# Three PSUM slots of two banks in place of two slots of four, in a pairwise field-product kernel

### What is the reference?

```python
# r_x: (2048, 32, 64), W: (496, 64, 64)
PAIRS = np.array(list(itertools.combinations(range(32), 2)))
xi, xj = x[:, PAIRS[:, 0]], x[:, PAIRS[:, 1]]
out = jnp.einsum('bpe,pfe->bpf', xi, W) * xj      # (2048, 496, 64)
```

### What was edited?

The eight PSUM banks are divided anew: three slots of two banks for products (one bank for each field of the couple) and two banks for turned fields alone. A couple is cut into pieces that each fit one bank per field, so a tile has 39 steps in place of 23, and no VectorE instruction has more than 1,024 products (2,048 before). The turns of the next tile follow steps 21, 25, 29 and 33, four couples each, and wait only for ScalarE to have emptied their bank.

```diff
--- before.py
+++ after.py
@@ -12,7 +12,7 @@
 M = N // 2
 PAIRS = N * (N - 1) // 2
 BANK = 512 // E
-HALF = 2 * BANK
+SLOTS = 3
 LOOP = PAIRS // 2
 START = 28
 BATCH = 4
@@ -42,24 +42,20 @@
 W_CHUNKS = [[0], [1], [2], [3], [4], [5], [6, 7], [8, 9], [10, 11, 12, 13, 14, 15]]
 W_CHUNK_OF = {m: c for c, couples in enumerate(W_CHUNKS) for m in couples}
 
-def split(n, own):
-
-    return [n] if n + own <= BANK else [n // 2, n // 2]
-
-
 
 
 STEPS = []
 for _m in range(M - 2):
-    _q = aligned(_m)
-    if _q + 1 > HALF:
-        _a = 8 if _q - 8 < HALF else (_q + 2) // 4 * 2
-        STEPS += [[(_m, 0, _a, False)], [(_m, _a, _q - _a, True)]]
-    else:
-        STEPS.append([(_m, 0, _q, True)])
+    _a, _q = 0, aligned(_m)
+    while _q - _a >= BANK:
+
+        _n = -(-(_q - _a + 1) // -(-(_q - _a + 1) // BANK))
+        STEPS.append([(_m, _a, _n, False)])
+        _a += _n
+    STEPS.append([(_m, _a, _q - _a, True)])
 STEPS.append([(M - 2, 0, aligned(M - 2), True), (M - 1, 0, 0, True)])
 NSTEP = len(STEPS)
-assert NSTEP % 2 == 1
+assert NSTEP % SLOTS == 0 and all(sum(p[2] + p[3] for p in s) <= BANK for s in STEPS)
 
 
 STORES = [[0], [1], [2], [3], [4], [5], [6], [7], [8, 9], [10, 11], [12, 13, 14, 15]]
@@ -73,9 +69,7 @@
               4: [(10, False), (0, True)], 6: [(1, True)], 7: [(2, True)], 8: [(3, True)], 10: [(4, True)]}
 
 
-FLIPS = {14: (0, 1), 20: (2, 3)}
-assert all(len(split(*p[2:])) == 1 for k in FLIPS for p in STEPS[k])
-assert all(sum(p[2] + p[3] for p in s) <= BANK for s in STEPS if len(s) > 1)
+FLIPS = {21: 0, 25: 1, 29: 2, 33: 3}
 
 
 def place(pair):
@@ -105,7 +99,8 @@
         staging = sb("staging", [P, LOOP * E])
         ident = sb("ident", [P, P])
 
-        products = [ctx.enter_context(nc.psum_tensor(f"products{k}", [P, 2, 2, BANK * E], F32)) for k in range(2)]
+        products = [ctx.enter_context(nc.psum_tensor(f"products{k}", [P, 2, BANK * E], F32)) for k in range(SLOTS)]
+        turned = [ctx.enter_context(nc.psum_tensor(f"turned{k}", [P, BANK * E], F32)) for k in range(2)]
 
         w_in = [sem(f"w_in{c}") for c in range(len(W_CHUNKS))]
         x_in = [sem(f"x_in{k}") for k in range(2)]
@@ -127,10 +122,6 @@
                 tile(2 * i + 2, i + 1, 0, False, False)
             tile(TILES - 1, TILES // 2 - 1, 1, False, True)
 
-        def flip_bank(b, slot):
-
-            return products[slot][:, 1, b % 2, :]
-
         @block.sync
         def _(sp):
             sp.dma_start(x_sb[0][:, :], x_rows[0:P, :]).then_inc(x_in[0], 16)
@@ -162,52 +153,48 @@
 
         @block.scalar
         def _(act):
-            def copy_left(t, buf, b, bank):
+            def copy_left(t, buf, b):
                 act.wait_ge(flipped, t * BATCHES + b + 1)
                 nc.scalar.copy(left[buf][:, b * BATCH:(b + 1) * BATCH, :].rearrange("p m b -> p (m b)"),
-                               bank).then_inc(left_set, 1)
-
+                               turned[b % 2][:, :]).then_inc(left_set, 1)
 
             for b in range(BATCHES):
-                copy_left(0, 0, b, products[1][:, b // 2, b % 2, :])
+                copy_left(0, 0, b)
 
             def tile(t, turn, buf, first, last):
                 if last:
                     return
-                for k, batches in FLIPS.items():
-                    for b in batches:
-                        copy_left(t + 1, 1 - buf, b, flip_bank(b, (buf + k) % 2))
+                for b in FLIPS.values():
+                    copy_left(t + 1, 1 - buf, b)
 
             each_tile(act, tile)
 
         @block.tensor
         def _(pe):
-            def flip(buf, b, bank):
+            def flip(t, buf, b, later=True):
+                if b >= 2 or later:
+
+                    pe.wait_ge(left_set, t * BATCHES + b - 1)
                 for c in range(BATCH):
                     m = b * BATCH + c
-                    done = nc.tensor.transpose(bank[:, c * P:(c + 1) * P], x_sb[buf][:, 2 * m * E:(2 * m + 2) * E],
-                                               ident[:])
+                    done = nc.tensor.transpose(turned[b % 2][:, c * P:(c + 1) * P],
+                                               x_sb[buf][:, 2 * m * E:(2 * m + 2) * E], ident[:])
                 done.then_inc(flipped, 1)
 
             pe.wait_ge(ident_set, 1)
             pe.wait_ge(x_in[0], 16)
-            for b in range(BATCHES):
-                flip(0, b, products[1][:, b // 2, b % 2, :])
+            flip(0, 0, 0, later=False)
+            flip(0, 0, 1, later=False)
+            flip(0, 0, 2, later=False)
+            flip(0, 0, 3, later=False)
 
             def tile(t, turn, buf, first, last):
                 w_seen, batch_seen = -1, -1
                 for k, pieces in enumerate(STEPS):
-                    slot = (buf + k) % 2
-                    if not first or k >= 2:
-
-                        pe.wait_ge(drained, t * NSTEP + k - 1)
-                    if first and k == 1:
-
-                        pe.wait_ge(left_set, BATCHES)
-                    for b in FLIPS.get(k - 2, ()):
-                        if not last:
-
-                            pe.wait_ge(left_set, (t + 1) * BATCHES + b + 1)
+                    slot = k % SLOTS
+                    if not first or k >= SLOTS:
+
+                        pe.wait_ge(drained, t * NSTEP + k - SLOTS + 1)
                     last_m = pieces[-1][0]
                     if first and W_CHUNK_OF[last_m] > w_seen:
                         w_seen = W_CHUNK_OF[last_m]
@@ -217,22 +204,19 @@
                         pe.wait_ge(left_set, t * BATCHES + batch_seen + 1)
                     at = 0
                     for m, a, n, own in pieces:
-                        for bank, size in enumerate(split(n, own)):
-                            more = own and bank == len(split(n, own)) - 1
-                            for half, size_here in ((0, size + more), (1, size)):
-                                if size_here:
-                                    rows = slice(half * E, (half + 1) * E)
-                                    col = (w_start(m) + a + bank * size) * E
-                                    done = nc.tensor.matmul(products[slot][:, bank, half, at * E:(at + size_here) * E],
-                                                            left[buf][rows, m, :], w_sb[rows, col:col + size_here * E],
-                                                            start=True, stop=True)
+                        for half, size in ((0, n + own), (1, n)):
+                            if size:
+                                rows = slice(half * E, (half + 1) * E)
+                                col = (w_start(m) + a) * E
+                                done = nc.tensor.matmul(products[slot][:, half, at * E:(at + size) * E],
+                                                        left[buf][rows, m, :], w_sb[rows, col:col + size * E],
+                                                        start=True, stop=True)
                         at += n + own
                     done.then_inc(multiplied, 1)
                     if k in FLIPS and not last:
                         if k == min(FLIPS):
                             pe.wait_ge(x_in[1 - buf], 16 * (turn + 1 if buf == 0 else turn + 2))
-                        for b in FLIPS[k]:
-                            flip(1 - buf, b, flip_bank(b, slot))
+                        flip(t + 1, 1 - buf, FLIPS[k])
 
             each_tile(pe, tile)
 
@@ -253,25 +237,20 @@
                     at = 0
                     for m, a, n, own in pieces:
                         top, bottom = place(first_pair(2 * m)) * E, place(first_pair(2 * m + 1)) * E
-                        banks = split(n, own)
-                        size = banks[0]
                         if n:
 
                             begin = top + (1 + a) * E
-                            dst = staging[:, begin:begin + size * E]
-                            dst = bass.AP(dst.tensor, dst.offset, [list(dst.ap[0]), [size * E, len(banks)],
-                                                                   [bottom + a * E - begin, 2], [1, size * E]])
+                            dst = staging[:, begin:begin + n * E]
+                            dst = bass.AP(dst.tensor, dst.offset, [list(dst.ap[0]), [bottom + a * E - begin, 2],
+                                                                   [1, n * E]])
                             j = 2 * m + 2 + a
-                            right = x_sb[buf][:, j * E:(j + size) * E]
-                            right = bass.AP(right.tensor, right.offset, [list(right.ap[0]), [size * E, len(banks)],
-                                                                         [0, 2], [1, size * E]])
-                            done = nc.vector.tensor_tensor(
-                                dst, products[slot][:, 0:len(banks), :, at * E:(at + size) * E], right, ALU.mult)
+                            right = x_sb[buf][:, j * E:(j + n) * E]
```

(9 more changed lines are left out.)

### Where does the old version spend its time?

The page is one execution under the profiler, slowest core; times in us unless marked ns, Lnnn a source line. Parts: engine busy times, 40 slices in busy tenths (PEclk is TensorE's granted clock), DMA queues, the critical chain, the costliest instruction groups (busy, mean ns, idle before and its releaser), DMA issues.

```text
span 688.5 us, 7937 instructions
## 1 busy us (share of the span) xinstructions
PE 551.3 (80%) x2784; PEld 258.5 (38%) x2784; DVE 583.1 (85%) x624; ACT 35.8 (5%) x65; POOL 0.7 (0%) x6
## 2 busy tenths in 40 slices
PE   5678788787878888788787888878888787887874
PEld 3233343333434343343343434334343433433332
DVE  3588889888898888989888898888989888898886
ACT  2000010000001000010000100000010000100000
POOL 0000000000000000000000000000000000000000
PEclk9989999999999999999999999999999999999999
DMA  8999999999999999999999999999999999999998
GB/s 361 411 431 430 423 428 423 427 410 427 401 430 424 403 427 397 430 421 408 426 401 425 413 416 421 407 424 399 428 422 410 425 397 431 415 411 418 382 422 368
DMA packets 28952, 285.33 MB, mean 414 GB/s; under 512 B 3216, under 2 KB 3216, under 8 KB 6160
## 3 DMA queue, kind: packets, MB, share of 16 engines
q1 hardware_dynamic: 28944, 285.23, 99.4%
HBM read 25.17 MB, written 260.05 MB: 414 GB/s over the span
## 4 chain that ended last, share of the span: by engine, by line
PE 36%; DMA 22%; issue 21%; DVE 20%; DVEq 1%; SPq 0%
PE products L226 31%; DMA out<-staging 21%; DVE staging L268 16%; PE products L188 5%; DVE staging L271 4%; DMA x_sb<-x 1%; DVEq L252 1%; SPq L149 0%; DVEq L94 0%
## 5 line engine op out<-in xcount | busy, mean ns | idle before, releaser
L268 DVE TENSOR_TENSOR staging<-products,x_sb 128x1024 f32<-128x1024 f32 (+7 forms) x368 | 565.0, 1543 | 99.2 <-PE products L226 88.9
L226 PE MATMUL products<-w_sb,left 64*128 64x384 f32 (+4 forms) x2528 | 519.1, 524 | 124.5 <-DVE staging L271 97.1
L226 PEld LDWEIGHTS products<-w_sb,left 64*128 64x128 f32 x2528 | 229.5, 186 | 396.2 <-DVE staging L271 203.4
L167 ACT COPY left<-products 128x512 f32<-128x512 f32 x64 | 34.6, 589 | 603.0 <-PE products L188 603.0
L271 DVE TENSOR_TENSOR staging<-products,x_sb 128x64 f32<-128x64 f32 x256 | 53.2, 213 | 0.0
L188 PE MATMUL products<-ident,x_sb 128*128 128x128 f32 x256 | 36.4, 289 | 5.8 <-DMA x_sb<-x 5.8
L188 PEld LDWEIGHTS products<-ident,x_sb 128*128 128x128 f32 x256 | 29.0, 146 | 26.8 <-issue 26.8
L167 ACT ACT_TABLE_LOAD x1 | 1.3, 1283 | 0.8 <-PEq L301 0.8
L160 POOL TENSOR_SCALAR_AFFINE_SELECT ident<-ident 128x128 f32<-128x128 f32 x1 | 0.3, 294 | 0.1
L158 POOL MEMSET ident<- 128x128 f32 x1 | 0.2, 205 | 0.3 <-POOLq L301 0.3
L301 POOL MEMSET const-bfloat16-1.0<- 128x1 bf16 x1 | 0.1, 102 | 0.0
## 6 DMA issues: line engine op xcount, KB each, us to landing
out<-staging SPq DMA_DIRECT2D x16, 1952.0 KB, 9.7
out<-staging SPq DMA_DIRECT2D x16, 1824.0 KB, 10.0
out<-staging SPq DMA_DIRECT2D x16, 1728.0 KB, 8.8
out<-staging SPq DMA_DIRECT2D x16, 1696.0 KB, 10.4
out<-staging SPq DMA_DIRECT2D x16, 1568.0 KB, 10.5
out<-staging SPq DMA_DIRECT2D x16, 1440.0 KB, 10.0
out<-staging SPq DMA_DIRECT2D x16, 1312.0 KB, 9.5
out<-staging SPq DMA_DIRECT2D x16, 1216.0 KB, 9.0
```

The source lines that it names most:

```text
L167: nc.scalar.copy(left[buf][:, b * BATCH:(b + 1) * BATCH, :].rearrange("p m b -> p (m b)"), bank).then_inc(left_set, 1)
L226: done = nc.tensor.matmul(products[slot][:, bank, half, at * E:(at + size_here) * E], left[buf][rows, m, :], w_sb[rows, col:col + size_her ...
L268: done = nc.vector.tensor_tensor(dst, products[slot][:, 0:len(banks), :, at * E:(at + size) * E], right, ALU.mult)
```

### How long did it take before?

| | |
|---|---|
| median of 3 runs | 690.19 us (689.65 to 690.5) |
| profiled execution | 690.52 us, span 688.5 us |
| PE (TensorE matmul) busy | 551.3 us, 80%, 2,784 instructions |
| PEld (weight load) busy | 258.5 us, 38% |
| DVE (VectorE) busy | 583.1 us, 85%, 624 instructions |
| ACT (ScalarE) busy | 35.8 us, 5% |
| HBM | 25.17 MB read, 260.05 MB written, 414 GB/s over the span |

### What was expected?

The prediction took the DMA queue to set the end once three slots relieved VectorE and TensorE. Of 4.1 us unfilled it booked 2.7 us as gained: 690.2 - 2.7 = 687.5 us, range 675 to 692.

### What happened to the run time?

New time over old: 1.0051, so slower.

The changed kernel takes 694.79 us (median of 9 runs, 691.75 to 695.57) against 690.5 us before (9 runs, 689.65 to 691.42): a ratio of 1.0051, 95% interval 1.004 to 1.0062. It is slower: by 4.3 us from the medians, by 3.5 us from the ratio; the runs of the changed kernel spread over 3.8 us. The profiled execution of the changed kernel took 695.41 us, with a span of 693.7 us.

What follows compares the result with a forecast made beforehand.

Steps and rivals of the forecast that it cites:

- what happens to the waits: VectorE, per tile: three slots take away most of 5.2 us of waiting; VectorE then waits for stores to leave staging.
- the price of an instruction: VectorE's 256 added instructions: about 143 ns each independent of size, at most 37 us more, 2.3 us per tile.
- the sign: Whole kernel's time against before: chances of 0.5 faster, 0.37 within 0.2% and 0.13 slower.
- The slower course: VectorE and TensorE: waits for products stay, smaller instructions add half their bound, 18 us: 708 us; slower given 0.13.
- the unfilled 4.1 us: DMA queue: 0.6% of the 688.5 us span not filled by packets; 2.7 us of it booked as gained.
- Both terms: DMA queue: bytes and stores left nearly as they were, and 2.7 us gained of the 4.1 us unfilled.
- The lower end, 674 us: DMA queue: stores queued deeper run steadily at 429 GB/s, 285.3 MB in 665 us plus start and tail; some weight.
- two limits close together: Where the change acts: DMA queue filled 99.4% of the span; VectorE and TensorE, VectorE busy 36.4 of 41.6 us per tile.

Runs made afterwards that it cites:

- x apart: Loads of the next tile's x issued by ScalarE's queue in place of SyncE's: 690.03 us in the changed kernel, 688.24 us in the kernel before.

### Why was the prediction wrong?

**The main cause.** The change made VectorE and TensorE faster, but then the DMA queue set the time per tile, and the queue was no faster; with more stores queued, it was slightly slower. With half of each store left out, one run each, the two engines took 41.60 us per tile before and 36.65 us after; with all stores a tile took 41.6 us before and 41.93 us after. For the same bytes, packets took 688.06 us per DMA engine after against 685.23 us before. The rise lies around the loads of x: behind 12 to 15 us of queued stores their packets took 394 ns against 335 before, 6.5 us more per DMA engine in all, of which the store just ahead of them gave back 3.1. When these loads alone were put on another queue, their packets took 310 ns and the changed kernel 690.03 us in place of 694.79. The same move took 2.0 us off the kernel before. So about half of the loss or somewhat more (2.8 of 4.3 us by the medians, 1.5 of 3.5 by the ratios) belongs to the place of these loads in the fuller queue. The rest was not taken apart.

**Right: what happens to the waits.** It was forecast that three slots take away most of VectorE's wait for products, and that VectorE then runs ahead until it waits for stores. The wait for products fell from 88.9 to 25.2 us, and 62.2 us of waiting for stores came in its place.

**Right as a bound: the price of an instruction.** The prediction bounded the fixed part of a VectorE instruction at 143 ns, from the means of two sizes, and said that it would be less where neighbours overlap. The durations of VectorE's instructions, added one by one, did rise by 38 us, 148 ns for each of the 256 added; its busy time, in which an overlap counts once, rose by 9.9 us, 39 ns each. Put alone into the kernel before, the 256 instructions cost 10.5 us on the clock, 41 ns each, and 64 ns each of busy time. This did not decide the sign, since the two engines were 5 us per tile faster all the same. The slower course that the prediction priced at 708 us, in which the waits for products stay, did not happen either: a slower kernel came by a way that it did not name.

**The step that failed: the DMA's time as a constant that can only be filled better.** The prediction took the unfilled 4.1 us as the only thing that could change in the DMA queue, and booked 2.7 us of them as gained, to 687.5 us, without a reason for that figure. Both terms went the other way, and the kernel took 694.79 us. The packets' own time, which the sum left as it was, rose by 2.8 us (3.1 by the rounded shares), and the unfilled time rose to 6.2 us. In the last 5 us only one of the 16 DMA engines was at work, at a share of 0.07. The kernel before had let the engines come together at the end: its last store completed on all 16 within 0.6 us, in place of 6.3. The lower end, 674 us, which supposed that a deeper queue would run steadily at 429 GB/s, went the same way: the queue was deeper and the mean rate 411 GB/s, where it had been 414.

**A reading that misled: a share of 99.4%.** The prediction saw two limits close together, and read the 0.6% that was left unfilled as room that faster engines would fill. The queue was full before, and yet the two engines set the pace: with half of each store the tile stayed at 41.60 us, and with the smaller VectorE instructions alone the kernel took 10.5 us more. Two limits stood at 41.6 us within a few tenths, and the chain of waits, which passed through a store in nearly each tile, could not tell them apart. Relieving the engines could gain almost nothing, and what it disturbed in the queue came out as loss.

**Held back, it does not recover.** With VectorE made to wait for a store at the start of each tile, the backlog and the trailing engine went (a store landed in 8.2 us in place of 14.6, and x packets took 334 ns), but the time rose to 698.72 us: the wait left the DMA engines unfilled for 8.4 us, and the stores' packets took longer. So this wait, at this place, did not undo the loss; others were not tried.

**What stays open.** Why x packets take longer where more stores are queued; why one DMA engine falls behind; why store packets took longer in the held-back kernel; and the 1.8 us that the changed kernel still loses to the kernel before when both load x from another queue.

The Trainium skill's page "DMA: Bandwidth & Descriptors" says under "Issuing engines are not separate DMA queues" that issuing from several engines at once saves only the sequencer's time to issue. Here the measurement decides otherwise: the same bytes on the same DMA engines took 4.8 us less in the one kernel and 2.0 us less in the other, with x packets at 310 ns.

The same page of the Trainium skill says under "Latency and other measured facts" that two of the DMA engines are usually slower than the rest in traces, and as a best guess puts that down to descriptors made by software. This trace agrees that one engine trails, by 4.2 us behind the next at the end, but does not say which it is, and its queue is listed as a hardware one, so that reason is not shown to hold here.

### What carries over to other kernels?

Before relieving a wait between two engines, take half of the load off the other limit and time the kernel: here one run with half of each store would have shown 41.60 us per tile on the engines alone, the same as with all stores, and the share of 99.4% a DMA queue with no room under it. Such a share says neither that the queue sets the pace nor that its packets cost the same when more is queued. Where the queue does set the pace, look at what the packets themselves take, above all those of a load that stands behind stores: put on its own queue, it was worth 4.8 us here, about as much as the change had lost.

### What did the runs show of the hardware?

A packet of 8,192 bytes read from HBM took 335 ns where a load landed 10 us after its issue behind stores, 394 ns where it landed after 14 us (334 ns where VectorE was held back and it landed after 12 us), and 310 ns on a queue of its own beside the stores; the time of the stores' packets gave back about half of that last gain (in the changed kernel all packets fell by 4.2 us per engine, x packets alone by 9.4 us: 84 ns, 8 packets, 14 loads).

TensorE's granted clock fell from 1.0 to 0.5 (from 2.4 to 1.2 GHz) in the changed kernel, after TensorE had stood idle waiting for VectorE, which waited for a store. TensorE in the timeline, the idle time before it in brackets:

```profile
453.92 4.42 PE L211 MATMUL products<-w_sb,left 64*128 64x448 f32 x12 [3.60 <-DVE staging L249]
```

Windows of the same stretch:

```profile
450.00:454.00 4.00, 0.40 (x4) 0.08 (x2) 1.36 (x2) 0.00 (x0) 0.00 (x0) 1.00 1.02 436
454.00:456.00 2.00, 1.89 (x8) 0.67 (x8) 2.00 (x4) 0.00 (x0) 0.00 (x0) 0.79 1.00 428
456.00:458.00 2.00, 2.00 (x8) 0.64 (x4) 1.99 (x2) 0.00 (x0) 0.00 (x0) 0.50 0.97 414
```

The DMA share stays at 0.97 or more through it, so here the slower clock left the queue filled. With x apart the mean granted clock was nearly as low (0.952 against 0.944; 0.993 in the kernel before), and the time was that of the kernel before. No run varied the clock alone.
